# Marking scores over a limit with ScalarE's Relu, and five smaller edits, in a top-64 attention kernel

## The diff under test

Six things are changed. (1) For tiles 2 to 7 the compare-and-multiply of GpSimd is replaced by a Relu on ScalarE, with scale 2^27 and a bias of 2^27 times the negated limit; GpSimd subtracts its result from the scores. Tile 1 stays as it was. (2) The choice gets a guard: in tiles 2 to 7 a row counts as found only if its threshold is above zero. (3) ScalarE copies all transposed probabilities of head j-2 before the second count of head j; before, those of the last two tiles came behind it. (4) The rotation multiplies by cosine and sine in one operation of 1024 columns, and its semaphore is gone. (5) The full search is a loop of the hardware with one copy ahead of it, no longer unrolled. (6) The factor in the third guess is capped at 0.85, before at 1.0.

```diff
+                def lift_over(j):
+                    act.wait_ge(lift_ready, per_head(b, j) + 1)
+                    act.wait_ge(topz_done, b * (HEADS * LATER) + (j * LATER + TOPZ0))
+                    for i in range(FIRST + 1, ST):
+                        nc.scalar.activation(tile(rest, i), xs(j, i), ACT.Relu, bias=lift[:, j % 2, i:i + 1],
+                                             scale=LIFT).then_inc(over_ready, 1)
...
                     if j >= 2:
-                        take_some(j - 2, range(2, ST - 2))
+                        take_some(j - 2, range(2, ST))
                     if j < HEADS:
                         count(j, 1)
-                    if j >= 2:
-                        take_some(j - 2, range(ST - 2, ST))
...
                     if j < HEADS:
+                        lift_over(j)
                         count(j, 2)
...
                 def take_off(j, some):
                     for i in some:
-                        nc.gpsimd.tensor_scalar(tile(rest, i), xs(j, i), limit[:, j % 2, i:i + 1], REMOVED,
-                                                ALU.is_gt, ALU.mult).then_inc(over_ready, 1)
-                        pool.wait_ge(over_ready, b * (HEADS * LATER) + (n + 1))
-                        nc.gpsimd.tensor_tensor(tile(rest, i), tile(rest, i), xs(j, i),
-                                                ALU.add).then_inc(z_done, 1)
+                        pool.wait_ge(over_ready, b * (HEADS * (LATER - 1)) + (n + 1))
+                        nc.gpsimd.tensor_tensor(tile(rest, i), xs(j, i), tile(rest, i),
+                                                ALU.subtract).then_inc(z_done, 1)
...
-                        nc.vector.tensor_tensor(rope[:, k % 2, 0, :], score[s_slot(*use)][:, 0:HALF],
-                                                cos[:, n * HALF:(n + 1) * HALF], ALU.mult).then_inc(rope_mul, 1)
-                        nc.vector.tensor_tensor(rope[:, k % 2, 1, :], score[s_slot(*use)][:, HALF:S],
-                                                sin[:, n * HALF:(n + 1) * HALF], ALU.mult).then_inc(rope_mul, 1)
-                        dve.wait_ge(rope_mul, b * (2 * len(R_USES)) + 2 * (k + 1))
-                        dve.sem_inc(freed[s_slot(*use)], 1)
+                        nc.vector.tensor_tensor(rope[:, k % 2, :, :].rearrange("p a s -> p (a s)"), score[s_slot(*use)][:, :],
+                                                trig[:, n, :], ALU.mult).then_inc(freed[s_slot(*use)], 1)
...
-                    nc.vector.tensor_scalar(change[:, 2, LT], change[:, 4, LT], 0.0, 1.0, ALU.max,
+                    nc.vector.tensor_scalar(change[:, 2, LT], change[:, 4, LT], 0.0, DAMPED, ALU.max,
                                             ALU.min).then_inc(vec_step, 1)
...
+                    nc.vector.tensor_scalar(lift[:, p, LIFTED], guess[:, p, 2, LIFTED], LIFT, None,
+                                            ALU.mult).then_inc(lift_ready, 1)
...
+                    nc.vector.tensor_reduce(thr[:, p, LT], picked[:, :, :], AX.X, ALU.add).then_inc(vec_step, 1)
+                    dve.wait_ge(vec_step, step())
+                    nc.vector.scalar_tensor_tensor(out=picks[:, LIFTED], in0=thr[:, p, LIFTED], scalar=0.0,
+                                                   in1=picks[:, LIFTED], op0=ALU.is_gt,
+                                                   op1=ALU.mult).then_inc(vec_step, 1)
...
-                                nc.vector.max(top8[:, 0, :], x).then_inc(redo_step, 1)
-                                for r in range(1, ROUNDS):
-                                    dve.wait_ge(redo_step, 2 * r - 1)
-                                    nc.vector.match_replace(w, top8[:, r - 1, :], x if r == 1 else w,
-                                                            REMOVED).then_inc(redo_step, 1)
-                                    dve.wait_ge(redo_step, 2 * r)
-                                    nc.vector.max(top8[:, r, :], w).then_inc(redo_step, 1)
...
+                                nc.vector.tensor_copy(w, x).then_inc(redo_step, 1)
+                                dve.wait_ge(redo_step, 1)
+                                nc.vector.max(top8[:, 0, :], w).then_inc(redo_step, 1)
+                                dve.wait_ge(redo_step, 2)
+                                with dve.Fori(1, ROUNDS) as _:
+                                    nc.vector.match_replace(w, top8[:, 0, :], w, REMOVED).then_inc(redo_step, 1)
+                                    dve.wait_ge(redo_step, 3)
+                                    nc.vector.max(top8[:, 0, :], w).then_inc(redo_step, 1)
+                                    dve.wait_ge(redo_step, 4)
+                                    dve.sem_inc(redo_step, -2)
```

More of the change, by code:

```diff
@@ L27 @@
 ROUNDS = TOPK // 8
-STEPS = 2 * ROUNDS - 1
 H2, DH2 = 16, 16
@@ L56 @@
 COUNTS = 3
+DAMPED = 0.85
+LIFT = 2.0 ** 27
 WINDOW = 16
@@ L130, with build @@
 PV0 = 3
-def build(nc, x_d, w1_d, wo1_d, wqk2_d, wv2_d, wo2_d, wff_d, cos_d, sin_d, ident_d, mask_d, search_d, out_d):
+def build(nc, x_d, w1_d, wo1_d, wqk2_d, wv2_d, wo2_d, wff_d, trig_d, ident_d, mask_d, search_d, out_d):
     with ExitStack() as ctx:
@@ L139, in sem @@
             return ctx.enter_context(nc.semaphore(name))
-        cos = sb("cos", [P, S])
-        sin = sb("sin", [P, S])
+        trig = sb("trig", [P, 2, 2 * HALF])
         ident = sb("ident", [P, P])
@@ L184, in build @@
         found = sb("found", [1, ST], mybir.dt.int32)
-        limit = sb("limit", [P, 2, ST])
+        limit = sb("limit", [P, 2])
+        lift = sb("lift", [P, 2, ST])
         thr = sb("thr", [P, 2, ST])
@@ L215, in build @@
         LT = slice(FIRST, ST)
+        LIFTED = slice(FIRST + 1, ST)
         quantile, inv_density, half_aim, rank0 = [search[:, n * ST:(n + 1) * ST] for n in range(4)]
@@ L262, in build @@
         t_freed = [sem("turn0_freed"), sem("turn1_freed")]
-        rope_mul = sem("rope_mul")
         rope_ready = sem("rope_ready")
@@ L272, in build @@
         over_ready = sem("over_ready")
+        mark_ready = sem("mark_ready")
         limit_ready = sem("limit_ready")
+        lift_ready = sem("lift_ready")
         z_done = sem("z_done")
@@ L353, in _ @@
         def _(sp):
-            for dst, src in ((cos, cos_d), (sin, sin_d), (ident, ident_d), (mask, mask_d), (search, search_d)):
+            for dst, src in ((ident, ident_d), (mask, mask_d), (search, search_d)):
                 sp.dma_start(dst[:, :], src).then_inc(consts_in, 16)
-            for dst, src in ((wff, wff_d), (wqk2, wqk2_d), (wv2, wv2_d), (wo2, wo2_d)):
+            for dst, src in ((trig, trig_d), (wff, wff_d), (wqk2, wqk2_d), (wv2, wv2_d), (wo2, wo2_d)):
                 sp.dma_start(dst[:, :, :], src).then_inc(consts_in, 16)
@@ L366, in load_w1 @@
                     if g >= 1:
-                        sp.wait_ge(rope_mul, b * (2 * len(R_USES)) + 2 * (R_AT["q", g - 1, 1, 1] + 1))
+                        use = ("q", g - 1, 1, 1)
+                        sp.wait_ge(freed[s_slot(*use)], s_before(b, *use) + (1 + ONE))
                     else:
@@ L844, in add_ropes @@
                         k = R_AT[use]
-                        pool.wait_ge(rope_mul, b * (2 * len(R_USES)) + 2 * (k + 1))
+                        pool.wait_ge(freed[s_slot(*use)], s_before(b, *use) + (1 + ONE))
                         n = use[-1]
@@ L870, in taken_off, with mark_first @@
                     hold(pool)
+                def mark_first(j):
+                    nc.gpsimd.tensor_scalar(tile(rest, FIRST), xs(j, FIRST), limit[:, j % 2:j % 2 + 1], REMOVED,
+                                            ALU.is_gt, ALU.mult).then_inc(mark_ready, 1)
+                    pool.wait_ge(mark_ready, per_head(b, j) + 1)
+                    nc.gpsimd.tensor_tensor(tile(rest, FIRST), tile(rest, FIRST), xs(j, FIRST),
+                                            ALU.add).then_inc(z_done, 1)
                 def take_off(j, some):
                     for i in some:
-                        n = j * LATER + i - FIRST
-                        nc.gpsimd.tensor_scalar(tile(rest, i), xs(j, i), limit[:, j % 2, i:i + 1], REMOVED,
-                                                ALU.is_gt, ALU.mult).then_inc(over_ready, 1)
-                        pool.wait_ge(over_ready, b * (HEADS * LATER) + (n + 1))
-                        nc.gpsimd.tensor_tensor(tile(rest, i), tile(rest, i), xs(j, i),
-                                                ALU.add).then_inc(z_done, 1)
+                        n = j * (LATER - 1) + i - FIRST - 1
+                        pool.wait_ge(over_ready, b * (HEADS * (LATER - 1)) + (n + 1))
+                        nc.gpsimd.tensor_tensor(tile(rest, i), xs(j, i), tile(rest, i),
+                                                ALU.subtract).then_inc(z_done, 1)
                 add_ropes(R_USES[:4], acc_copied)
@@ L889, in _ @@
                     hold(pool)
-                    take_off(j, range(FIRST, ST))
+                    mark_first(j)
```

(29 more changed lines are left out.)

## The program it belongs to

```python
q = apply_rope(q, cos, sin); k = apply_rope(k, cos, sin)
scores = jnp.einsum('bhqd,bhkd->bhqk', q, k) / np.sqrt(DHEAD)
scores = jnp.where(causal_mask[None, None], NEG_INF, scores)
topk_vals, _ = jax.lax.top_k(scores, TOP_K)          # TOP_K = 64
threshold = topk_vals[..., -1:]
scores = jnp.where(scores < threshold, NEG_INF, scores)
weights = jax.nn.softmax(scores, axis=-1)
out = jnp.einsum('bhqk,bhkd->bhqd', weights, v)
```

## The kernel as it stood

| what | value |
|---|---|
| time, median of 3 | 10494.04 us (10490.47 to 10498.48) |
| time of the profiled execution | 10494.72 us |
| its span | 10492.6 us |
| VectorE busy | 7596.6 us (72%) |
| TensorE busy, matmuls | 6750.4 us (64%) |
| ScalarE busy | 5431.2 us (52%) |
| GpSimd busy | 4156.5 us (40%) |

### Profiler output for the unedited kernel

One profiled execution on the slowest core, in us unless ns is written; L12 is line 12 of the kernel. 1 busy time (PEld: TensorE's weight loads), 2 busy tenths in 40 slices (PEclk: granted clock), 3 DMA queues, 4 the chain that ended last, 5 costly groups with the idle time before them and its releaser, 6 DMA issues. The chain is left out here.

```text
span 10492.6 us, 118413 instructions
## 1 busy us (share of the span) xinstructions
PE 6750.4 (64%) x30080; PEld 4263.2 (41%) x30080; DVE 7596.6 (72%) x17598; ACT 5431.2 (52%) x11120; POOL 4156.5 (40%) x2383
## 2 busy tenths in 40 slices
PE   5665757567566676566656666666675766656766
PEld 3444235452344523445235441444523545234552
DVE  7777667866777667776677766777766876677766
ACT  4554645446444564455645546444564555644546
POOL 4544055440544405444045530544404544054530
PEclk7777877768767787777877678776687777876768
DMA  0000100001000010000100001000010000100001
GB/s 23 5 5 2 65 17 5 5 2 65 16 5 5 4 63 16 5 5 5 63 16 5 5 14 64 5 5 5 2 65 17 5 5 4 63 16 5 5 11 60
DMA packets 99737, 199.13 MB, mean 19 GB/s; under 512 B 7568, under 2 KB 24336, under 8 KB 98832
## 3 DMA queue, kind: packets, MB, share of 16 engines
q1 hardware_dynamic: 98832, 189.50, 5.2%
HBM read 113.98 MB, written 75.50 MB: 18 GB/s over the span
## 5 line engine op out<-in xcount | busy, mean ns | idle before, releaser
L875 POOL TENSOR_SCALAR big<-big,limit 128x256 f32<-128x256 f32 (+6 forms) x896 | 2309.7, 2578 | 2209.1 <-DVE limit L1092 2209.1
L699 ACT ACTIVATE sign<-big,guess 128x256 bf16<-128x256 f32 (+6 forms) x2688 | 2185.5, 815 | 473.0 <-DVE guess L1039 237.6
L479 PE MATMUL banks<-kT,qT 128*128 128x512 f32 (+3 forms) x3072 | 1531.0, 631 | 955.6 <-DVE big L977 875.1
L512 PE MATMUL banks<-v,probT 128*128 128x64 f32 x9216 | 1642.9, 348 | 576.1 <-ACT probT L718 576.1
L512 PEld LDWEIGHTS banks<-v,probT 128*128 128x128 f32 x9216 | 1618.5, 268 | 645.9 <-ACT probT L718 401.9
L1284 DVE TENSOR_REDUCE nmax<-banks 128x1 f32<-128x1024 f32 x1024 | 1216.7, 1216 | 303.4 <-PE banks L609 296.8
L878 POOL TENSOR_TENSOR big<-big 128x256 f32<-128x256 f32 (+6 forms) x896 | 1403.0, 1566 | 74.7
L735 ACT ACTIVATE spread<-mean_var 128x7 f32<-128x7 f32 x128 | 26.6, 208 | 2593.5 <-DVEq L1026 2593.5
L1164 DVE SCALAR_TENSOR_TENSOR big<-big,thr 128x128 f32<-128x128 f32 (+7 forms) x1024 | 1057.2, 1048 | 348.1 <-issue 344.0
L479 PEld LDWEIGHTS banks<-kT,qT 128*128 128x128 f32 x3072 | 629.2, 238 | 1577.3 <-DVE big L977 1069.6
L789 ACT ACTIVATE big<-banks,nmax 128x1024 f32<-128x1024 f32 x1024 | 1127.8, 1112 | 239.5 <-PE banks L622 187.5
(11 more groups left out here) (126 smaller groups left out, 8019.5 us busy)
## 6 DMA issues: line engine op xcount, KB each, us to landing
q_stack<-big SPq DMA_DIRECT2D x128, 256.0 KB, 2.6
k_stack<-big SPq DMA_DIRECT2D x128, 256.0 KB, 2.9
big<-q_stack SPq DMA_DIRECT2D x128, 256.0 KB
big<-k_stack SPq DMA_DIRECT2D x128, 256.0 KB
w<-in_w SPq DMA_DIRECT2D x32, 832.0 KB, 4.6
x_in<-in_x SPq DMA_DIRECT2D x8, 1024.0 KB, 7.7
wo<-in_wo SPq DMA_DIRECT2D x32, 256.0 KB, 2.9
out<-acc SPq DMA_DIRECT2D x8, 1024.0 KB, 5.4
```

The lines of the kernel that those rows point to most:

```text
L479: nc.tensor.matmul(score[s_slot(*use)][:, a:e], qT[:, h // 2, i * P:(i + 1) * P], kT[:, h % 2, a:e], start=True, stop=(e < n))
L512: last = nc.tensor.matmul(pv[j % 2][:, i * DH:(i + 1) * DH], probT[:, i % 2, m, :], v1[:, j // GH % 2, m, :], start=(m == 0), stop=(m == i))
L699: nc.scalar.activation(sign[:, n % 2, 0:(i + 1) * P], xs(j, i), ACT.Sign, bias=guess[:, j % 2, m, i:i + 1], accum_out=signs[:, j % 2, m, i ...
L875: nc.gpsimd.tensor_scalar(tile(rest, i), xs(j, i), limit[:, j % 2, i:i + 1], REMOVED, ALU.is_gt, ALU.mult).then_inc(over_ready, 1)
```

## A guess before measuring

VectorE was taken to bound the first attention. 10494 - 150 - 200 - 100 - 50 - 100 - 50 + 70 = 9914 us, put at 9900 for some shorter waits at exponentials and scores; range 9620 to 10220 us.

## Measured

The kernel now needs 4.0% less time.

The changed kernel takes 10078.8 us (median of 4, 10070.91 to 10090.9) against 10496.26 us for the kernel before in the same comparison. The ratio is 0.9601, with a 95% interval of 0.9584 to 0.9618: 417 us, or 4.0%, faster. The profiled execution took 10071.39 us with a span of 10069.6 us.

The account below looks back on a forecast made before the run.

Parts of the forecast that it names:

- relief of GpSimd: First attention, bound by VectorE: taking GpSimd's compare away, about 18 us a head, buys nothing by itself.
- the Relus fit into ScalarE's idle time: ScalarE, each head: six Relus of about 0.85 us, some 5 us, fit into 20 us of idle time.
- the earlier transposes: VectorE's waits behind the second count: 150 us off the output projection's, 200 us off the values', the rest returning elsewhere.
- the comparison gets 100 us cheaper: VectorE's comparison with the threshold, 1048 ns against about 810 undisturbed: 100 us off with GpSimd done sooner.
- the shorter code behind the branch: VectorE's 344 us idle on issue ahead of the threshold comparison: shorter code may save 50 us.
- fewer searches: Full searches on VectorE, 22 tiles: the cap may change their number, 100 us off with large doubt.
- the rotation saves 50 us: Rotation as one operation: about 0.3 us saved in each of 192 pairs, 50 us.
- guard and lift: Added operations in each head: guard 0.4 us and lift 0.15 us, costing 70 us in all.
- the way to the other side: Delayed second count holds up the third guess 3 us a head; loops and failed rows add 300: 10600 us, slower 0.08.

## Review

### Why the time came out as it did, and what of the prediction held

The change made the kernel 417 us faster (10496.26 to 10078.8 us). **The main cause is the shorter code of the full search, not the marks that the change is built around.** In each head VectorE branches over the full search, which few tiles need. With that search as a loop instead of unrolled code, VectorE's idle time ahead of the comparison with the threshold fell from 348 to 175 us. With the loop alone the kernel gained 153 us. With the loop alone taken out of the full change the kernel took 10309.13 us, about 240 us more. (Of these, 83 us lie where VectorE meets GpSimd's subtractions: 179 us in the comparison less 96 us in the copy of the first rows.) The other gains are smaller: the cap of 0.85 alone 111 us, the order of the transposes alone 68 us (34 to 103). What the order is worth beside the other parts was not measured; in the full change the three waits that it moves fell by 152 us on balance. The marks by Relu with their guard are a loss: 137 us alone, about 66 us in company. The rotation as one operation was not run by itself; its rows give 35 us of busy time and some 45 us of waits around it.

Point by point:

- *That VectorE bounds the kernel and relief of GpSimd buys nothing by itself.* Right as to the bound, and the relief bought nothing. With the marks and the guard alone GpSimd lost 2114 us of busy time and the kernel was 137 us slower.
- *That the Relus fit into ScalarE's idle time.* Right in the total, but they are not free. They cost 606.6 us, 4.7 us a head, and ScalarE still waits 1763.8 us for VectorE's variances. With the marks taken out of the full change VectorE waited 74 us less for ScalarE's second count and 38 us less for the input of the first guess.
- *That the earlier transposes take 150 us off the wait for the output projection and 200 us, net, off the values' wait.* The direction was right, the mechanism incomplete and the size off. Those waits fell by 129 and 315 us, but the wait for the second count rose by 292 us, where about 184 us had been allowed for. Net -152 us and not -350. With this edit alone the kernel gained only 68 us; the first guess then also met GpSimd's last additions (743 ns instead of 254 for one small operation, 63 us). The prediction counted only the second count's 5.7 us. TensorE's clock moved as well: before, TensorE stood 3.77 us for the late transposes in one head, and its last 30 multiplications with the values ran at a granted clock of 0.50 in 6.50 us; with the order changed they ran at 1.00 in 3.46 us.
- *That the comparison gets 100 us cheaper because GpSimd is done sooner.* Wrong, and the step failed in its mechanism. GpSimd has less work, but what remains, reading two operands from SBUF, is what holds VectorE's comparison up. (In one head of the kernel before, a comparison of 640 columns beside GpSimd's old one-input compare took 0.86 us, as when undisturbed; one of 512 columns beside its addition took 1.41 us instead of 0.75, and one of 768 columns 2.21 us instead of 1.00.) With the marks and the guard alone the comparison rose from 1048 to 1338 ns. In the full change it stands at 1060 ns, and the copy of the first rows went from 577 to 1289 ns, 91 us more. What counts is which operations of the two engines meet, not how long GpSimd is busy.
- *That the shorter code behind the branch saves 50 us.* The direction was right, the size was off by three to five times: 153 us alone, 240 us in company. Two things were left out. The idle time on issue, 344 us before, is halved and not trimmed. And while VectorE stood there, GpSimd had time to start its subtractions; with the search unrolled in the changed kernel the comparison takes 1234 ns, with the loop 1060 ns.
- *That fewer searches save 100 us.* Right: 22 tiles became 14, and the cap alone gave 111 us. The size was luck, as the prediction had nothing from which to tell how many searches would go. The loop's turns gave part back, 36.6 us ahead of the value load of 98 turns.
- *That the rotation saves 50 us and that guard and lift cost 70 us.* About right: 35 us of busy time plus waits; lift, guard and the smaller limit add about 40 us.
- *That the way to the other side is 3 us a head for the delayed second count, with more failed rows.* Partly so. The wait rose by 292 us, 2.3 us a head, and was outweighed; fewer tiles had a failed row, 14 after 22.

The forecast of 9900 us was 179 us too low, and its range of 9620 to 10220 us held. The terms for the order (200 us too much) and for the comparison together with the copy (about 200 us too much) were partly made good by the branch (100 to 190 us too little). That the time fell within the range is therefore partly luck: the largest gain expected was the order, and the largest gain measured was the loop.

The parts do not add. The four alone give 68 + 153 + 111 - 137 = 195 us; with some 80 us for the rotation that is 275, and 417 were measured. The two kernels with a part left out show where much of the missing 142 us lies: the loop is worth 87 us more in company, and the marks cost 71 us less. For the loop the rows say why: without it VectorE stood 3 to 4 us at the branch while GpSimd started its subtractions, and the comparison rose from 1060 to 1234 ns. That the marks cost less in company for the same reason is likely, but no kernel with only marks and loop was run. The two overlap, so they are not summed. How the order's worth changes in company was not measured.

### What to carry to other kernels

Code that is hardly ever executed still has a price if an engine must branch over it: read the idle time on issue behind the branch, and try making rare code short with a loop even though the loop itself is slower. Before moving work off an idle engine, list which of its operations hold up the bounding engine and when; cutting GpSimd's busy time in half made this kernel slower, because mostly the conflicting operations were left, packed together. When one wait is removed by reordering an engine's queue, price what now stands later in that queue: here 438 us of waits went and 303 us came back with the order alone. Look also at what TensorE's clock was behind a wait that is to go.

### What was not expected of the hardware

- A copy of 64x128 fp32 values on VectorE takes 223 ns when GpSimd is quiet (28.6 us over 128, in the kernel with the marks and the guard alone) and 1289 ns on average in the changed kernel, with single ones at 2.25 us. GpSimd pays too: its subtraction of 1024 columns takes 2790 ns in the changed kernel; the addition of the same size took 2354 ns before. The Trainium skill, page "SBUF — State Buffer", section "Who interferes with whom", puts such copies among the operations that can take the shared ports; the two times of this copy agree.
- A branch over the unrolled search held VectorE for 3.7 us from the end of the read flags to the next operation in one head of the kernel before; in the changed kernel it was 1.39 us. Going back to the head of the hardware loop, with the lowering of its semaphore, cost 0.41 us (54.7 us over 132 times).
